# Last image of a vision tower: order of its step, and where the first experts' weights are loaded

## The chip, the cores and the metric

One core of a Trainium2 chip runs the whole program in one launch. The metric is the device time of that launch in microseconds (us). The kernel before takes 3260.22 us (median of 3 runs, 3258.9 to 3266.69). The engines are TensorE (PE, with its weight loads as PEld), VectorE (DVE), ScalarE (ACT), GpSimd (POOL) and SyncE (SP, which here only issues DMAs).

## The reference, cut to what matters

```python
h = tok(x, z, pos_enc)                 # patches -> 64 images x 196 tokens x 192, hyperbolic position sum
h = concat([cls_tok, h])               # 197 tokens per image
h = h + attn(layernorm(h))             # 8 heads, and two chained group attentions
h = h + moe(layernorm(h))              # below
# moe, over all T = 64*197 tokens, E = 128 experts, K = 6, CAP = 192
sig = sigmoid(x @ Wg.T); choice = sig + e_bias
topk_idx = top_k(choice, 6); topk_w = 2.5 * sig[topk_idx] / sum(sig[topk_idx])
# each expert takes its first CAP tokens in token order, the rest are dropped
xb = x[token_buf]                      # (E, CAP, 192)
g, u = split(xb @ W_gate_up)           # (E, CAP, 464) each
routed = scatter_add((silu(g) * u) @ W_down * w)
shared = (silu(x @ Wsg) * (x @ Wsu)) @ Wsd     # hidden width 928
return routed + shared
```

## The kernel before, in words

The program has three blocks: `embed` (patches to tokens, in 8 tiles), `layer` (one image at a time: attention, router, shared feed-forward, dispatch) and `experts` (one expert at a time). Between two blocks all engines meet. The order of the work is written out by hand: each engine has its own program, and engines wait for each other on semaphores.

**`layer`** is a pipeline over steps s = 0 to 65. A step does attention for image s, the normalisation, router and feed-forward of image s - 1, and the last product (`down_part`), the output and the dispatch of image s - 2. So step 64 (`s == IMAGES`) has no attention: it has the feed-forward of image 63 and the end of image 62. Step 65 has only the end of image 63. In the feed-forward of a step:

- TensorE turns the normalised rows (`turn_rows`), makes the router's `logits`, eight chunks of the hidden layer (`ffn_chunk`, 10 matmuls each, in banks 5 and 6 by turns), and, at the end of the step, `counts`: products of the 0/1 mask of chosen experts with a triangular matrix and with ones, which give each token's place in its expert. `counts` writes bank 5 (`BF`), so it waits until the gates have read the chunks there.
- ScalarE splits the rows in a high and a low half (`split_rows`), fills the token's expert weights into its row (`fill_weights`), takes `exp` of the logits (`route_exp`) and `tanh` of each chunk.
- VectorE takes the reciprocals (`sigmoid`, four pieces), adds the bias, finds the six best (`best_choices`, `strike`, `fill_mask`), gates the chunks (`chunk_gate`), reads the counts (`place_tokens`) and, one step later, computes the weights (`weigh`) and the slots (`choose_slots`, pieces 0 to 3). `outputs` adds the shared part and frees the buffer for the store.
- GpSimd sends each row to its six slots in HBM (`dispatch`, L780 to L793): 12 indirect DMAs per image, behind the weights and the slots of that image. Image 62 is dispatched in step 64, image 63 after the last step. `norm2_apply` writes a row buffer (`xrow`) again two steps later and waits for the dispatch that read it.
- SP loads the tokens of image s + 2 and stores the output of image s - 2 (L718 to L763), all in one queue in order.

**`experts`** keeps the rows of 8 experts (`e_xb`, 240.8 KB each) and the weights of 4 (`e_w`: 464 and 232 KB in two DMAs, `e_wd`: 336 and 12 KB in two DMAs) in buffers. SP issues rows and weights of experts 0, 1 and 2, the first half of the weights of 3, and the rows of 3 to 6 (L1628 to L1633), then one expert's loads per step. ScalarE and VectorE split the weights in two halves of 16 bits each (L1707 to L1710, L1752 and L1753), TensorE turns the rows (L1662), does the up product in two halves (L1654) and the down product (L1688), and GpSimd adds the result rows to the output in HBM (L1810). At the end the two partial outputs are merged by one DMA.

## Time and profile before

| | |
|---|---|
| median of 3 runs | 3260.22 us |
| the profiled execution | 3281.51 us, its span 3279.8 us |
| mean granted TensorE clock | 0.976 of 2.4 GHz |
| TensorE, weight loads busy | 3061.0 us (93%), 2831.8 us (86%) |
| VectorE, ScalarE, GpSimd busy | 2415.5 (74%), 1818.3 (55%), 1398.2 us (43%) |
| last instruction of `layer` before the seam | 2367.5 us |
| first DMA issue of `experts` | 2370.15 us |
| merge of the two outputs issued, the last instruction | 3228.51 us |

The span runs from the first to the last instruction. The page cuts it in 40 slices of 82 us. All stretches and instructions below are in microseconds from the start of the span. A row of the timeline gives the start, the duration, the engine, the line, the operation, what it writes and reads, how many there are, and in brackets how long the engine sat idle before it and what ended that. A window row gives for each engine the busy time and the number of instructions, then the granted clock of TensorE as a part of the full one, the busy share of the DMA engines and the GB/s that they moved.

### The profile page before, as it was taken

The numbers are of one execution on the slowest core, as the hardware profiler recorded it, in microseconds if no ns is written. First come the engines' busy times: TensorE is split into PE (matmuls) and PEld (weight loads), VectorE is DVE, ScalarE is ACT, GpSimd is POOL, SyncE is SP. The second block draws the span as 40 slices with busy tenths as digits, with TensorE's granted clock in tenths as the row PEclk, the third lists the DMA queues.
The fourth block names the chain that finished last, engine by engine and source line by source line (L and its number), as shares of the span: only waits on it lengthen the run. The fifth ranks groups of instructions, "written<-read, shape, count | busy, mean of one in ns | idle before, by whom it ended". The sixth has DMA issues, their size and how long they took to land. (4 is left out here: it accounts for less than half of the span.)

```text
span 3279.8 us, 86201 instructions
## 1 busy us (share of the span) xinstructions
PE 3061.0 (93%) x30520; PEld 2831.8 (86%) x30520; DVE 2415.5 (74%) x6465; ACT 1818.3 (55%) x4696; POOL 1398.2 (43%) x1393
## 2 busy tenths in 40 slices
PE   6999599999999999999999999999599999999992
PEld 6999388888888988888888888888599999999992
DVE  4667388788888888888888878878477776677771
ACT  3666356555555555555555655655255555555551
POOL 1222235445445445445445444544434444444441
PEclk9999699999999999999999999999899999999996
DMA  8759931000000000000000000000199999999996
GB/s 190 192 151 275 278 122 39 19 17 19 16 13 17 15 12 16 15 11 15 14 11 13 14 11 12 13 11 8 30 226 221 217 194 199 206 209 211 220 211 129
DMA packets 228474, 312.80 MB, mean 95 GB/s; under 512 B 70966, under 2 KB 170139, under 8 KB 223682
## 3 DMA queue, kind: packets, MB, share of 16 engines
q1 hardware_dynamic: 154018, 272.51, 36.4%
q0 software_dynamic: 74384, 39.33, 6.4%
q8 instruction: 45, 0.74, 0.1%
q14 instruction: 27, 0.22, 0.0%
HBM read 231.22 MB, written 186.24 MB: 127 GB/s over the span
## 5 line engine op out<-in xcount | busy, mean ns | idle before, releaser
L790 POOL DMA_INDIRECT xdisp<-xrow,slot x768 | 753.7, 981 | 248.3 <-issue 226.8
L1014 PE MATMUL PS<-k_wsd,inter 116*99 116x192 f32 x2048 | 379.1, 329 | 0.1
L1688 PE MATMUL PS<-e_wd,e_inter 116*96 116x192 f32 x2048 | 354.3, 326 | 0.5 <-DVE e_inter L1766 0.5
L1688 PEld LDWEIGHTS PS<-e_wd,e_inter 116*96 116x96 f32 x2048 | 322.8, 163 | 0.9 <-DVE e_inter L1766 0.8
L1014 PEld LDWEIGHTS PS<-k_wsd,inter 116*99 116x99 f32 x2048 | 322.0, 167 | 1.0 <-DVE inter L1447 0.3
L1810 POOL DMA_INDIRECT out<-e_yb,e_tokn x128 | 192.1, 1501 | 262.9 <-DMA out<-e_yb,e_tokn 163.1
L1810 POOL DMA_INDIRECT out_h<-e_yb,e_tokn x128 | 190.5, 1488 | 213.2 <-issue 98.9
L1654 PE MATMUL PS<-e_x1h,e_w1h 128*116 128x192 f16 x1024 | 255.3, 249 | 24.0 <-DVE e_w2hl L1753 23.6
L1752 DVE SCALAR_TENSOR_TENSOR e_w1l<-e_w,e_w1h 128x464 f16<-128x464 f32 x256 | 164.1, 641 | 154.2 <-ACT e_w2hl L1709 153.4
L1197 ACT ACTIVATE tanh<-PS 116x198 f32<-116x198 f32 x512 | 171.6, 335 | 190.3 <-PE PS L818 190.3
L818 PE MATMUL PS<-f_x1h,k_ws1h 128*116 128x198 f16 x1024 | 257.8, 252 | 3.1 <-DVE inter L1447 1.9
L818 PE MATMUL PS<-f_x2lh,k_ws2hl 128*116 128x198 f16 x1024 | 254.2, 248 | 0.0
L818 PE MATMUL PS<-f_x2h,k_ws2hl 128*116 128x198 f16 x1024 | 254.0, 248 | 0.0
L818 PE MATMUL PS<-f_x1h,k_ws1l 128*116 128x198 f16 x1024 | 253.8, 248 | 0.0
L818 PE MATMUL PS<-f_x1l,k_ws1h 128*116 128x198 f16 x1024 | 253.5, 248 | 0.0
L1726 ACT ACTIVATE e_act<-PS 116x384 f32<-116x384 f32 x256 | 123.7, 483 | 233.2 <-PE PS L1654 232.2
L1654 PE MATMUL PS<-e_x2lh,e_w2hl 128*116 128x192 f16 x1024 | 252.6, 247 | 0.0
L1654 PE MATMUL PS<-e_x2h,e_w2hl 128*116 128x192 f16 x1024 | 252.4, 246 | 0.0
L1654 PE MATMUL PS<-e_x1h,e_w1l 128*116 128x192 f16 x1024 | 252.3, 246 | 0.0
L1654 PE MATMUL PS<-e_x1l,e_w1h 128*116 128x192 f16 x1024 | 252.1, 246 | 0.0
L775 POOL TENSOR_TENSOR rstd<-ve,k_mhalf 99x2 f32<-99x2 f32 x64 | 77.0, 1203 | 406.5 <-DVE ve L1276 406.5
L1380 DVE TENSOR_REDUCE peak<-PS 99x8 f32<-99x1576 f32 x128 | 230.1, 1797 | 25.6 <-PE PS L917 25.6
(253 smaller groups left out, 9138.9 us busy)
## 6 DMA issues: line engine op xcount, KB each, us to landing
e_w<-in_L_ffn_W_gate_up SPq DMA_DIRECT2D x128, 464.0 KB, 6.6
e_wd<-in_L_ffn_W_down SPq DMA_DIRECT2D x128, 336.0 KB
ximg<-in_x SPq DMA_DIRECT2D x24, 1568.0 KB
e_xb<-xdisp SPq DMA_DIRECT2D x128, 240.8 KB, 15.1
e_w<-in_L_ffn_W_gate_up SPq DMA_DIRECT2D x128, 232.0 KB, 16.3
xdisp<-empty SPq DMA_DIRECT2D x5, 3852.0 KB, 43.3
xdisp<-xrow,slot POOLq DMA_INDIRECT x768
xdisp<-zeros SPq DMA_DIRECT2D x1, 11556.0 KB, 46.5
```

The source lines that it names most:

```text
L775: nc.gpsimd.tensor_tensor(rstd1[:], ve1[:], t["mhalf"][:], ALU.pow).then_inc(rstd1_ready, 1)
L790: nc.gpsimd.indirect_dma_start(xdisp[:, :], bass.IndirectOffsetOnAxis(slot[0:rows, p, tile, k:k + 1], 0), xrow[0:rows, p, tile, :], None, ...
L818: ins = mm(dst, l, r, start=(n == 0), stop=(n == len(pairs) - 1))
L1014: ins = mm(PS[0:ROWS, BF + 1, tile * DIM:(tile + 1) * DIM], cols(inter[:, j, :], tile), t["wsd"][:, j, :], start=(j == 0), stop=(j == SCHU ...
L1197: nc.scalar.activation(tanh[:, j % 2, :], PS[0:ECHUNK, BF + j % 2, 0:PADDED], ACT.Tanh, scale=0.5 / SPLIT).then_inc(tanh_ready, 1)
L1380: V.tensor_reduce(peak[:, :, blk, :, HEAD_DIM].rearrange("p t h -> p h t"), PS[0:ROWS, 0:QUAD, 0:2 * PADDED].rearrange("p h (t k) -> p h t ...
L1654: ins = mm(dst, l, r, start=(n == 0), stop=(n == len(pairs) - 1))
L1688: ins = mm(PS[0:HALF, BY, tile * DIM:(tile + 1) * DIM], inter[:, b % 2, j, s], wd[:, b % DEEP, j, :], start=(j == 0), stop=(j == ECHUNKS - 1))
L1726: nc.scalar.activation(act_g[:, m], PS[0:ECHUNK, BG + m, 0:2 * CAP].rearrange("p (j s) -> p j s", j=2), ACT.Silu, scale=1.0 / SPLIT).then_ ...
L1752: V.scalar_tensor_tensor(pair(w1l, p, m), pair(w1, d, m), SPLIT, pair(w1h, p, m), ALU.mult, ALU.subtract)
L1810: nc.gpsimd.indirect_dma_start((out, out2)[b % 2][0:NTOK], bass.IndirectOffsetOnAxis(tokn[:, b % DEEP, tile:tile + 1], 0), yb[:, b % DEEP, ...
```

## The change: what it does

1. The step `s == IMAGES` has an order of its own on TensorE, ScalarE and VectorE. The router of image 63 comes before its feed-forward: logits, exponential, then two chunks, then `counts`, which writes bank 0 and does not wait for the gates; then the other six chunks. VectorE does all four slot pieces of image 62 before `outputs`, and the weights, the row's token numbers and the four slot pieces of image 63 in this step, before the gates of chunks 2 to 7. ScalarE fills the weights of image 63 between tanh 1 and tanh 2. Step 65 keeps the down product, `outputs` and the store. GpSimd's program is unchanged.
2. The weight buffers of the experts and their eight semaphores are made before `layer`, in memory beside that of `layer`, and the 14 weight DMAs that SP issued at the start of `experts` are issued by SP in step 3 of `layer`, behind the load of image 5 and ahead of the store of image 1. At the start of `experts` SP issues the rows of experts 0 to 6 alone.

```diff
@@ layer, SP: step @@
+                if isinstance(s, int) and s == 3:
+                    load_up, load_down = weight_loads(sp, ew, Wgu, Wd)
+                    for e in range(DEEP - 1):
+                        load_up(e, e)
+                        load_down(e, e)
+                    load_up(DEEP - 1, DEEP - 1)
                 if down:
                     store(s - 2, par)
@@ layer, TensorE: counts @@
-            def counts(s):
+            def counts(s, bank=BF):
                 pe.wait_ge(mask_ready, s)
-                pe.wait_ge(inter_ready, SCHUNKS * s - 1)
+                if bank == BF:
+                    pe.wait_ge(inter_ready, SCHUNKS * s - 1)
...
@@ layer, TensorE: step @@
+                if isinstance(s, int) and s == IMAGES:
+                    down_part(s, 0)
+                    project(s)
+                    down_part(s, 1)
+                    turn_rows(s, par)
+                    for part in (2, 3, 4):
+                        down_part(s, part)
+                    logits(s)
+                    ffn_chunk(s, 0)
+                    ffn_chunk(s, 1)
+                    counts(s, LAST)
+                    for j in range(2, SCHUNKS):
+                        ffn_chunk(s, j)
+                    return
@@ layer, ScalarE: step @@
+                if isinstance(s, int) and s == IMAGES:
+                    turned_rows(s)
+                    split_rows(s)
+                    fill_weights(s - 2, par)
+                    route_exp(s)
+                    chunk_tanh(s, 0)
+                    chunk_tanh(s, 1)
+                    fill_weights(s - 1, 1 - par)
+                    chunk_tanh(s, 2)
...
+                    return
@@ layer, VectorE: step @@
+                if isinstance(s, int) and s == IMAGES:
+                    weigh(s - 2)
+                    fill_rows(s - 2, par)
+                    hidden_rows(s, parf)
+                    choose_slots(s - 2, par, 0)
+                    norm2_stats(s, parf)
+                    norm2_apply(s, half_f, parf)
+                    for piece in (1, 2, 3):
+                        choose_slots(s - 2, par, piece)
+                    low_rows(s)
+                    outputs(s, half, par)
+                    sigmoid(s, 0)
+                    sigmoid(s, 1)
+                    chunk_gate(s, 0)
+                    sigmoid(s, 2)
+                    sigmoid(s, 3)
+                    best_choices(choose(s))
+                    fill_mask(strike(s))
+                    chunk_gate(s, 1)
+                    place_tokens(s, LAST)
+                    row_chain = Steps(dve, c_row, N_ROW * (s - 1))
+                    weigh(s - 1)
+                    fill_rows(s - 1, 1 - par)
+                    for piece in range(4):
+                        choose_slots(s - 1, 1 - par, piece)
+                    chunk_gate(s, 2)
...
+                    return
+                if isinstance(s, int) and s > IMAGES:
+                    outputs(s, half, par)
+                    return
@@ experts, SP @@
-            for e in range(DEEP - 1):
-                load_rows(e, e)
-                load_up(e, e)
-                load_down(e, e)
-            load_up(DEEP - 1, DEEP - 1)
-            for e in range(DEEP - 1, LOOP - 1):
+            load_up, load_down = weight_loads(sp, ew, Wgu, Wd)
+            for e in range(LOOP - 1):
                 load_rows(e, e)
@@ program @@
+        ew = tuple(ctx.enter_context(nc.sbuf_tensor(k, v, fp32)) for k, v in (
+            ("e_w1", [FIRST, DEEP, 2, KIND]), ("e_w2", [REST, DEEP, 2, KIND]), ("e_wd", [ECHUNK, DEEP, ECHUNKS, DIM])))
+        ew += tuple([ctx.enter_context(nc.semaphore(f"{k}{b}")) for b in range(DEEP)] for k in ("w_in", "d_in"))
```

`weight_loads` holds the functions `load_up` and `load_down` of the kernel before, word for word.

## Rows read from the trace of the kernel before

**Rows 1.** The page: TensorE busy, in tenths, in 40 slices of the span.
```profile
PE   6999599999999999999999999999599999999992
```

**Rows 2.** Windows around the seam: busy time of each engine, clock, DMA share, GB/s.
```profile
2320.00:2335.00 15.00, 10.34 (x52) 9.02 (x50) 5.85 (x23) 3.05 (x10) 1.78 (x3) 0.77 0.04 11
2352.00:2370.00 18.00, 0.00 (x0) 0.00 (x0) 0.00 (x0) 0.00 (x0) 11.71 (x12) 0.58 0.06 11
2370.00:2380.00 10.00, 0.87 (x4) 0.56 (x4) 2.11 (x5) 1.93 (x5) 0.00 (x0) 0.50 0.92 229
```

**Rows 3.** Timeline of GpSimd, the dispatches of images 62 and 63.
```profile
2333.62 1.05 POOL L790 DMA_INDIRECT xdisp<-xrow,slot  x1 [9.81 <-DVE slot L1367]
...
2352.45 0.99 POOL L790 DMA_INDIRECT xdisp<-xrow,slot  x1 [3.51 <-DVE slot L1367]
...
2366.55 0.96 POOL L790 DMA_INDIRECT xdisp<-xrow,slot  x1 [0.30 <-issue]
```

**Rows 4.** Timeline of SP: last store of `layer`, first load of `experts`.
```profile
2351.79 0.36 SPq L733 DMA_DIRECT2D out_h<-obuf  x1
2370.15 0.34 SPq L1615 DMA_DIRECT2D e_xb<-xdisp  x1
```

**Rows 5.** Timeline of TensorE at the start of `experts`.
```profile
2380.60 0.90 PE L1662 MATMUL PS<-k_ident,e_xb 96*128 96x96 f32 x4 [6.25 <-DMA e_xb<-xdisp]
...
2384.88 0.41 PE L1654 MATMUL PS<-e_x1h,e_w1h 128*116 128x192 f16 x1 [0.18 <-DVE e_w2hl L1753]
...
2396.65 0.55 PE L1662 MATMUL PS<-k_ident,e_xb 96*128 96x96 f32 x4 [2.90 <-DMA e_xb<-xdisp]
```

**Rows 6.** Timeline of ScalarE: the first split of weights.
```profile
2377.57 0.59 ACT L1709 ACTIVATE e_w1h<-e_w 128x464 f16<-128x464 f32 x1 [2.32 <-DMA e_w<-in_L_ffn_W_gate_up]
```

**Rows 7.** Windows over the experts' stage.
```profile
2400.00:2625.00 225.00, 225.00 (x2164) 223.88 (x2163) 173.78 (x361) 131.43 (x326) 106.40 (x72) 1.00 1.09 222
2625.00:3025.00 400.00, 378.51 (x3551) 367.06 (x3550) 280.76 (x593) 226.00 (x532) 176.78 (x119) 1.00 1.04 203
3025.00:3200.00 175.00, 172.96 (x1664) 170.89 (x1663) 132.13 (x277) 102.11 (x249) 83.13 (x55) 1.00 1.05 217
```

**Rows 8.** Timeline of VectorE in step 64.
```profile
2332.50 0.16 DVE L1367 TENSOR_SCALAR slot<-best 99x16 uint32<-99x16 f32 x1
...
2341.34 0.43 DVE L1304 TENSOR_TENSOR choice<-sig,k_ebias 99x256 f32<-99x256 f32 x1
...
2343.62 0.36 DVE L1322 TENSOR_SCALAR mask<-struck 99x256 bf16<-99x256 f32 x1
...
2345.28 0.43 DVE L1346 TENSOR_TENSOR place<-PS,taken 99x256 f32<-99x256 f32 x1
...
2345.95 0.42 DVE L1330 TENSOR_TENSOR wraw<-sig,mask 99x256 f32<-99x256 f32 x1
...
2349.26 0.28 DVE L1365 MAX8 best<-code 99x8 f32<-99x128 f32 x1
```

**Rows 9.** Timeline of ScalarE in step 64.
```profile
2327.14 0.70 ACT L1107 ACTIVATE xrow<-wraw,winv 99x128 f32<-99x128 f32 x2
...
2334.80 0.42 ACT L1193 ACTIVATE elog<-elog 99x256 f32<-99x256 f32 x1
```

**Rows 10.** Timeline of TensorE in steps 64 and 65.
```profile
2324.57 0.92 PE L979 MATMUL PS<-k_ident,xrow 99*128 99x99 f32 x4 [3.04 <-DVE xrow L1432]
2325.29 6.15 PE L1014 MATMUL PS<-k_wsd,inter 116*99 116x192 f32 x20
...
2345.39 5.44 PE L1014 MATMUL PS<-k_wsd,inter 116*99 116x192 f32 x32
```

**Rows 11.** Timeline of SP in step 3: end of the load of image 5.
```profile
441.51 0.38 SPq L727 DMA_DIRECT2D hin<-hseq  x1
```

**Rows 12.** Window at the end of the dispatch of image 0.
```profile
454.00:456.00 2.00, 1.91 (x20) 1.91 (x21) 1.70 (x6) 0.98 (x4) 0.82 (x1) 1.00 0.41 126
```

**Rows 13.** Timeline of VectorE: the row buffer written again in step 3.
```profile
462.26 0.67 DVE L1432 TENSOR_SCALAR xrow<-h,mv,rstd 99x192 f32<-99x192 f32 x2
```

More of the change, by code:

```diff
@@ L25 @@
 FIRST, REST = 128, 64
+KIND, DEEP, EVEN = EHID, 4, 112
 SPLIT = 16.0
@@ L565, in embed, with layer @@
     ctx.close()
-def layer(nc, PS, t, cls_tok, hseq, xdisp, out, out2):
+def layer(nc, PS, t, ew, Wgu, Wd, cls_tok, hseq, xdisp, out, out2):
     ctx = ExitStack()
@@ L689, in layer @@
     BH, BF, BL = 4, 5, 7
+    LAST = 0
     def tiles(bank, rows, width, used=None):
@@ L1017, in down_part @@
                     ins.then_inc(down_ps, 1)
-            def counts(s):
+            def counts(s, bank=BF):
                 pe.wait_ge(mask_ready, s)
-                pe.wait_ge(inter_ready, SCHUNKS * s - 1)
+                if bank == BF:
+                    pe.wait_ge(inter_ready, SCHUNKS * s - 1)
                 tri, ones = t["tri"], t["ones"]
                 first, second = mask[:, 0, :], mask[0:ROWS - 1, 1, :]
-                product(PS[0:ROWS, BF, 0:EXPERTS], [(tri[:], first)])
-                product(PS[0:ROWS, BF, EXPERTS:2 * EXPERTS], [(ones[:], first), (tri[0:ROWS - 1, :], second)])
-                product(PS[0:ROWS, BF, 2 * EXPERTS:3 * EXPERTS],
+                product(PS[0:ROWS, bank, 0:EXPERTS], [(tri[:], first)])
+                product(PS[0:ROWS, bank, EXPERTS:2 * EXPERTS], [(ones[:], first), (tri[0:ROWS - 1, :], second)])
+                product(PS[0:ROWS, bank, 2 * EXPERTS:3 * EXPERTS],
                         [(ones[:], first), (ones[0:ROWS - 1, :], second)]).then_inc(count_ps, 1)
@@ L1202, in step @@
             def step(s, half, par, att, ffn, last=False, down=True):
+                if isinstance(s, int) and s == IMAGES:
[7 more added lines that the diff above has]
+                    chunk_tanh(s, 2)
+                    chunk_tanh(s, 3)
+                    chunk_tanh(s, 4)
+                    chunk_tanh(s, 5)
+                    chunk_tanh(s, 6)
+                    chunk_tanh(s, 7)
+                    return
                 if att:
@@ L1215, in step @@
                     split_rows(s)
-                if down:
+                if down and not (isinstance(s, int) and s > IMAGES):
                     fill_weights(s - 2, par)
@@ L1339, in fill_rows, with place_tokens @@
                 assert row_chain.n == N_ROW
-            def place_tokens(s):
+            def place_tokens(s, bank=BF):
                 link = ffn_chain.link
                 dve.wait_ge(count_ps, s)
-                link(V.tensor_tensor(place[:], tiles(5, ROWS, EXPERTS), both(taken[:]), ALU.add))
-                V.tensor_tensor(taken[:], taken[:], PS[0:ROWS, 5, 2 * EXPERTS:3 * EXPERTS], ALU.add
+                link(V.tensor_tensor(place[:], tiles(bank, ROWS, EXPERTS), both(taken[:]), ALU.add))
+                V.tensor_tensor(taken[:], taken[:], PS[0:ROWS, bank, 2 * EXPERTS:3 * EXPERTS], ALU.add
                                 ).then_inc(count_used, 1)
@@ L1535, in layer, with weight_loads, load_up, load_down @@
     ctx.close()
-def experts(nc, PS, t, Wgu, Wd, xdisp, out, out2):
+def weight_loads(sp, ew, Wgu, Wd):
+    w1, w2, wd, w_in, d_in = ew
+    dn = Wd.rearrange("e (j p) d -> e p j d", p=ECHUNK)
+    def load_up(e, b):
+        up = Wgu[bass.ds(e, 1)].rearrange("e p (k f) -> (e p) k f", k=2)
+        sp.dma_start(w1[:, b], up[0:FIRST]).then_inc(w_in[b], 16)
+        sp.dma_start(w2[:, b], up[FIRST:DIM]).then_inc(w_in[b], 16)
+    def load_down(e, b):
+        down = dn[bass.ds(e, 1)].rearrange("e p j d -> (e p) j d")
+        for some in (slice(0, EVEN), slice(EVEN, ECHUNK)):
+            sp.dma_start(wd[some, b], down[some]).then_inc(d_in[b], 16)
+    return load_up, load_down
+def experts(nc, PS, t, ew, Wgu, Wd, xdisp, out, out2):
     ctx = ExitStack()
@@ L1545, in sem @@
         return ctx.enter_context(nc.semaphore(name))
-    KIND, DEEP, LOOP, EVEN = EHID, 4, 8, 112
-    w1 = sb("e_w1", [FIRST, DEEP, 2, KIND])
-    w2 = sb("e_w2", [REST, DEEP, 2, KIND])
-    wd = sb("e_wd", [ECHUNK, DEEP, ECHUNKS, DIM])
+    LOOP = 8
+    w1, w2, wd, w_in, d_in = ew
     xb = sb("e_xb", [HALF, LOOP, 2, XCOLS])
@@ L1563, in experts @@
     yb = sb("e_yb", [HALF, DEEP, 2, DIM])
-    w_in = [sem(f"w_in{b}") for b in range(DEEP)]
-    d_in = [sem(f"d_in{b}") for b in range(DEEP)]
     x_in = [sem(f"x_in{b}") for b in range(LOOP)]
@@ L1858, in program @@
               hseq, xdisp, out)
-        layer(nc, PS, t, cls_tok, hseq, xdisp, out, out2)
-        experts(nc, PS, t, Wgu, Wd, xdisp, out, out2)
+        ew = tuple(ctx.enter_context(nc.sbuf_tensor(k, v, fp32)) for k, v in (
+            ("e_w1", [FIRST, DEEP, 2, KIND]), ("e_w2", [REST, DEEP, 2, KIND]), ("e_wd", [ECHUNK, DEEP, ECHUNKS, DIM])))
+        ew += tuple([ctx.enter_context(nc.semaphore(f"{k}{b}")) for b in range(DEEP)] for k in ("w_in", "d_in"))
+        layer(nc, PS, t, ew, Wgu, Wd, cls_tok, hseq, xdisp, out, out2)
+        experts(nc, PS, t, ew, Wgu, Wd, xdisp, out, out2)
 _INS = ["x", "cls_tok", "L0_tok_z", "L0_tok_pos_enc", "L0_attn_w_qkv", "L0_attn_w_g0", "L0_attn_w_g1",
```

15 lines of the change are left out of this document (6 added, 9 removed).

## The prediction

> **What bounds the kernel now.** Read the 40 slices of the page first. TensorE is at 9 tenths nearly everywhere; the dips are in the first slice, the fifth, the 29th and the last [rows 1]. The diff touches nothing that runs in the other three, so the dip in the 29th (2296 to 2378 us) is where its effect has to lie. Next, busy time by stretch around it [rows 2]: from 2352 to 2370 us TensorE, VectorE and ScalarE do nothing, and only GpSimd works. From 2370 to 2380 the DMA engines are nearly full while TensorE has 0.87 us of work. The instructions in order say why. The last image's 12 indirect DMAs leave GpSimd from 2352.45 to 2367.51 (2366.55 plus 0.96) [rows 3], and the experts' first load is issued at 2370.15, 2.64 us behind [rows 4]. Then TensorE waits for rows twice, 6.25 and 2.90 us [rows 5], and ScalarE 2.32 us for weights [rows 6]. So the seam is bounded first by the path router, slots, dispatch, and then by the experts' first transfers. Inside the experts, TensorE loses nothing of the first 225 us, 22 of the next 400 and 2.0 of the last 175, with the DMA engines full in all three [rows 7].
>
> **Change 1: the router in front of the feed-forward (step 64).** Times are those of the profiled execution.
>
> Image 62's dispatch. Its slots were converted at 2332.50, behind `outputs`, and the dispatch began at 2333.62, 0.96 us after that instruction's end [rows 3, 8]. All inputs of piece 3 were there earlier, so in the new order it runs before `outputs`. What is late next are the weights: `fill_weights` starts at 2327.14 and takes 0.70 us [rows 9]. With the same 0.96 us the dispatch starts at 2328.8. Twelve issues take 15.06 us (2352.45 to 2367.51) [rows 3], so GpSimd is free at 2343.9.
>
> Image 63's slots. The exponential now follows the logits at once, not behind a tanh. The "plus one" ended at 2335.22 [rows 9]; I put it 1.07 us earlier, at 2334.15 (the tanh waited for chunk 0, the exponential does not). Then on VectorE: four reciprocals of 0.46 to 0.55 us and one gate pair (0.68) between them, 2.7 us, to 2336.9; choice 0.57, the maxima 0.6, strike and mask about 1.6 (the starts of choice and mask lie 2.28 apart with a gate of 0.65 between) [rows 8], to 2339.1. Counts follow on TensorE and `place` at 2339.7 to 2339.9 (TensorE has room, below). From `place` to the first multiplication of the weights took 0.67 us, and from there to the end of the last maximum 3.59 us (2345.95 to 2349.54) [rows 8]. Before, the conversion then waited for `outputs` until 2351.34; now it follows: slots at 2344.3. Image 63's dispatch therefore starts at 2345.2 and takes 15.06 us [rows 3]: GpSimd ends at 2360.3, not 2367.5. **The term is -7.2 us.** It can't be much more, since the two dispatches back to back from 2328.8 last until 2359.2 (-8.3). If the dozen handovers in this chain cost 0.1 us more each than I allow, it is -6.
>
> What it adds: TensorE has nothing between chunk 1 (ends about 2335.1) and the counts (2339.1), and the gates of chunks 2 to 7 wait on VectorE until the slots are out at 2344.3. Six chunks of some 1 us with their gates then end near 2351.4 (an estimate from the gates' 0.7 us and the start at 2344.3), the 32 down matmuls take 5.44 us [rows 10], and from their end to the end of the last store's issue it was 1.32 us (2350.83 to 2352.15) [rows 4, 10]: 2358.2. If a store's end costs the same 2.64 us as the last dispatch, this path would let the experts start at 2360.8, GpSimd's at 2362.9. The cover is 2 us thick, no more.
>
> The added waits: `fill_weights(63)` stands in front of tanh 2 on ScalarE and waits for VectorE's `winv` until about 2341.8, so tanh 2 is at 2342.8; nobody wants it before VectorE is done with the slots at 2344.3. The counts in bank 0 wait for the mask alone, and bank 0 is not used by anyone at that step.
>
> **Change 2: weights loaded in step 3.** At the experts' start seven row loads stand alone. Before, three weight loads (about 1 MB each) and a fourth in part stood between them. ScalarE was free at 2375.25 and waited to 2377.57 [rows 6]; TensorE's second transposes waited for rows until 2380.60 and its second half of expert 0 began at 2384.88 [rows 5]. New, counted from the first load: rows of expert 0 as before, ScalarE splits the weights at 5.1, VectorE ends its part at 7.7, TensorE's first half runs from 7.7 to 10.9 at the low clock (3.2 us, as before), the second half starts at 10.9 against 14.73. That is -3.8. The wait of 2.90 for the fourth rows goes too (seven row loads are 1.7 MB, 7.4 us at the 229 GB/s of 2370 to 2380 [rows 2], all landed by 11), and 0.3 of small waits behind it. **The term is -7.0 us.** If rows were late all the same, as little as -2.3 (ScalarE's wait alone); the most is -9.1 (6.25 + 2.90 less 0).
>
> Does a head start reach the end? From 2400 to 2625 TensorE is full beside full DMA engines, and after it is not [rows 7]. The buffers are four experts deep in both kernels, and nothing but the start has changed, so a lead is used up within the four and the later loss of TensorE repeats, shifted. I count 0 (bounds below).
>
> What step 3 pays. The weights are 14 DMAs on SP's queue, 3.9 MB, put behind load(5), whose last issue ends at 441.9 [rows 11]; at 229 GB/s they take 17 us, until some 459. The store behind them in the same queue is due with `outputs` of step 3, later than xrow is written at 462.26 [rows 13]. GpSimd's dispatch of image 0 runs at the same time: its last data move in the 2 us from 454 at 126 GB/s with the engines 0.41 busy [rows 12], and xrow's buffer is written again at 462.26 [rows 13]. That leaves 6 us. If the dispatch gets none of the engines until 459, its 1.3 MB take 5.7 us more and end at 465: 3 us late, paid in full by TensorE, which has no idle time there. If it gets half, nothing. I take +1, bounds 0 and +5.
>
> Here a rule of the Trainium skill bears on the case. The trace shows at no place a dispatch beside a full SP queue, only the 6 us of cover [rows 12, 13]. "DMA: Bandwidth & Descriptors", section "Queues, rings and completion order", says that each DMA engine takes turns between the queues that have work, a packet at a time. By it the dispatch is slowed but not stopped, and the sum would have +0 to +2 here; without it, +3. My +1 stands by the bounds alone.
>
> **The sum.** -7.2 -7.0 +1.0 = -13.2 us. On the profiled execution, 3281.5 us (span 3279.8 and 1.7 around it), that is 3268.3. The profiled execution is 21 us above the median of the runs, 3260.2; both terms lie in one seam that every run has, so I carry the difference over: **3247 us**.
>
> **Rivals.**
> A. *The clock falls a second time and the store path ends last.* For it: in step 64 TensorE waited 3 us before the row transposes at 2324.57, and the stretch from 2320 shows a mean granted clock of 0.77 [rows 2]; 20 down matmuls took 6.15 us there, 32 took 5.44 later at full clock [rows 10], that is 0.31 against 0.17 us each (1.2 and 2.4 GHz). The gap in front of the counts is 4 us. Against: the chunks behind it keep TensorE half busy for 5 us before the down matmuls. Price: 32 times 0.14 = 4.4 us on the down matmuls and up to 3 on the chunks; with 2 us of cover, the seam ends up to 5 us later: -8, 3252 us.
> The Trainium skill, "TensorE: Matmul & The Clock Gate", section "What's actually happening", makes the slow clock the default that only activity lifts; by it the gap before the counts brings the slow clock again. The trace agrees for the gap before 2324.57.
> B. *The lead is swallowed.* The experts' stage is limited by transfers and not by TensorE, so the -7.0 of change 2 is given back by the time that the stage ends. For it: the DMA engines are at their full share even where TensorE is full [rows 7]. Against: where they are the limit, TensorE must idle, and for 225 us it doesn't. -6, 3254 us.
> C. *Slower.* The stretch in which weights come too late begins at once and lasts to the end. Its loss is 5.4% (22 of 400 us) [rows 7]; over the other 400 us that is 22 less the 2 already lost, +20, and with -13.2 the kernel ends at +7, 3267 us; slower from the point where the stretch is 13 us of loss, 240 us, longer. The point from which it decides: the experts' loads fall behind TensorE when a weight lands later than the four-expert lead. For it: the cover is thin, as the DMA engines have no room left in the good stretch. Against: bytes, order and depth of these loads are unchanged, and the start has fewer in the queue.
> D. *The weights gain nothing because rows are the late part*, and step 3 costs its 5: -7.2 -2.3 +5 = -4.5, 3256 us.
> E. *More*: the later loss shrinks with the cleaner start, by 10 of its 24 us: -23, 3237 us.
>
> **How the numbers follow.** Forecast 0.60, A 0.16, B 0.08, C 0.05, D 0.04, E 0.07. A measurement of this kernel can tell 0.3%, 9.8 us, from no change. The forecast is faster nearly always (0.58 of 0.60), A in 0.06 of its 0.16, E always, and 0.04 is left for B and D together; this makes faster 0.75, same 0.20, slower 0.05 (C). The range 3237 to 3256 leaves C out and a little at the lower end; the forecast's own is 3243 to 3251, from -17.4 (no cost in step 3, both terms at their larger end) to -9.
>
> **What would show it.** In the changed profile: image 62's dispatch starts some 5 us earlier than before counted from the start of step 64, and image 63's follows it with at most 1 to 2 us between; no engine but GpSimd is idle for more than about 5 us before the experts' first load; TensorE's down matmuls of step 65 take 5.4 us (9.8 shows A). ScalarE waits for no weight of experts 0 to 3, and TensorE's second half of expert 0 starts 11 us behind the first load; no wait for rows follows. In step 3 the wait before xrow is written shows the collision's price. Wrong would be a first load of the experts less than 5 us earlier from step 64, or a stage from there to its last matmul that is not 6 us shorter than before.

## The result, and the profile after

The changed kernel takes 3236.38 us (median of 4 runs, 3229.51 to 3237.28), the kernel before beside it 3263.45 us (4 runs, 3258.9 to 3266.69): a ratio of 0.9918, 95% interval 0.9895 to 0.9942. That is 27 us, where 13 were forecast: faster, as forecast, but twice as much, and the median lies 0.6 us below the forecast range of 3237 to 3256 us. In a second measurement (`changed, again` in the table below) the ratio is 0.9892. The profiled executions are 44.3 us apart (3281.51 and 3237.24 us, spans 3279.8 and 3235.6), because the first profile of the kernel before is a long execution of it.

The page of the changed kernel: TensorE's slices, the queue of SP (packets, MB, share of 16 engines over the span), and SP's row loads (KB each, median us from issue to landing).

```profile
PE   6999499999999999999999999999979999999992
...
q1 hardware_dynamic: 154018, 272.51, 32.6%
...
e_xb<-xdisp SPq DMA_DIRECT2D x128, 240.8 KB, 5.0
```

The same two lines on the page of the kernel before:

```profile
q1 hardware_dynamic: 154018, 272.51, 36.4%
...
e_xb<-xdisp SPq DMA_DIRECT2D x128, 240.8 KB, 15.1
```

The dip of the 29th slice has become a 7 in the 30th [rows 1]. But the other two lines say more: the same packets and the same megabytes took 3.8 points of the span less of engine time, and rows land in a third of the time.

Windows of the changed kernel, for [rows 2] and [rows 7]. The stage of the experts starts with its first load at 2367.18.

```profile
2320.00:2335.00 15.00, 11.68 (x74) 10.51 (x72) 9.21 (x32) 3.66 (x11) 3.77 (x5) 0.89 0.01 0
...
2349.40:2367.20 17.80, 8.00 (x60) 7.28 (x58) 3.45 (x9) 1.18 (x4) 11.72 (x12) 0.90 0.06 12
2367.00:2377.00 10.00, 4.28 (x24) 3.65 (x25) 4.00 (x9) 5.14 (x11) 0.00 (x0) 0.50 0.67 175
2397.00:2622.00 225.00, 225.00 (x2165) 223.84 (x2164) 173.61 (x362) 131.09 (x324) 112.44 (x73) 1.00 0.90 219
2622.00:3022.00 400.00, 400.00 (x3853) 397.99 (x3851) 308.65 (x642) 233.05 (x576) 198.83 (x128) 1.00 0.90 219
```

In the 400 us in which TensorE was busy for 378.51 before [rows 7] it now loses nothing, and the DMA engines move 219 GB/s at a share of 0.90, where they moved 203 at 1.04. (The profile's figure for this share can go over 1.) This is the part that the prediction did not have.

**The seam.** The two dispatches of the changed kernel on GpSimd (image 62 from 2333.92, image 63 from 2349.46), for [rows 3]:

```profile
2333.92 1.05 POOL L800 DMA_INDIRECT xdisp<-xrow,slot  x1 [5.03 <-ACT xrow L1133]
...
2349.46 0.99 POOL L800 DMA_INDIRECT xdisp<-xrow,slot  x1 [0.31 <-issue]
...
2363.57 0.96 POOL L800 DMA_INDIRECT xdisp<-xrow,slot  x1 [0.30 <-issue]
```

SP, for [rows 4]:

```profile
2359.94 0.36 SPq L737 DMA_DIRECT2D out_h<-obuf  x1
2367.18 0.81 SPq L1704 DMA_DIRECT2D e_xb<-xdisp  x2
```

VectorE, for [rows 8]; the first line is the end of the step before, which serves as a common mark:

```profile
2323.52 0.41 DVE L1387 TENSOR_TENSOR place<-PS,taken 99x256 f32<-99x256 f32 x1
...
2330.60 0.17 DVE L1408 TENSOR_SCALAR slot<-best 99x16 uint32<-99x16 f32 x1
...
2342.98 0.42 DVE L1387 TENSOR_TENSOR place<-PS,taken 99x256 f32<-99x256 f32 x1
...
2347.25 0.17 DVE L1408 TENSOR_SCALAR slot<-best 99x16 uint32<-99x16 f32 x1
```

In the kernel before that mark lay at 2318.44. From it to the first load were 51.71 us, and are 43.66: 8.05 us less. (Over all profiles of this study the six with the new order of step 64 have 43.4 to 44.5 us; of the eight with the old order six have 51.7 to 51.8, one 50.23, and the second profile of the kernel before 48.66.) TensorE in the changed kernel, for [rows 10], with the counts between:

```profile
2330.37 4.65 PE L1024 MATMUL PS<-k_wsd,inter 116*99 116x192 f32 x20
...
2342.45 0.26 PE L828 MATMUL PS<-mask,k_tri 99*99 99x128 bf16 x1 [3.62 <-DVE mask L1363]
...
2353.54 5.44 PE L1024 MATMUL PS<-k_wsd,inter 116*99 116x192 f32 x32 [1.22 <-DVE inter L1488]
```

TensorE at the start of the experts, for [rows 5]; the second transposes wait for VectorE's work on the first, and no longer for rows:

```profile
2370.21 0.87 PE L1737 MATMUL PS<-k_ident,e_xb 96*128 96x96 f32 x4 [11.23 <-DMA e_xb<-xdisp]
2372.78 0.87 PE L1737 MATMUL PS<-k_ident,e_xb 96*128 96x96 f32 x4 [1.70 <-DVE e_x2lh L1834]
2374.46 0.41 PE L1729 MATMUL PS<-e_x1h,e_w1h 128*116 128x192 f16 x1 [0.81 <-DVE e_w2hl L1828]
```

**Where the 44.3 us between the profiles are.** Up to the mark the changed kernel is 5.1 us later, a difference that was there before any edited line had run (SP's store of image 0 at 437.65 before and 442.80 after) and that the other runs show in both directions. The seam gives 8.05. From the first load to the start of the last down product it was 849.4 us and is 808.1: 41.3. The merge behind it takes 49.7 us in both. So the stage of the experts holds nearly all, and only 6.6 us of it lie in its first 30 us (TensorE busy there for 16.99 us before, for 23.61 after). That is confirmed by a fixed point in the work: VectorE's row-number conversion for expert 3 starts 44.7 us behind the first load before and 37.4 after, 7.3 us earlier (6.5 against the second profile of the kernel before).

**The new sign.** What SP waited for in the stage, from the list of waits (us in total, times, longest) of the kernel before:

```profile
SPq L1619 <- DVE e_w2hl L1753: 30.6, 32, 2.0
...
ACT e_w1h L1709 <- DMA e_w<-in_L_ffn_W_gate_up: 117.9, 70, 2.7
```

and of the changed kernel, whose list has no wait of ScalarE for weights at all:

```profile
SPq L1622 <- DVE e_w2hl L1828: 408.0, 124, 6.6
```

After the change SP waits until a weight buffer comes free for each of the 124 experts whose weights it loads in this stage: the buffers are full. Before, it waited so 32 times, and for less than a tenth of the time: most buffers were free already, and the loads for them stood in the queue. I call that queue heaped, and the other shallow.

### The profile page after: what moved, and what is told of

The parts are those of the page before. It is cut to its first block and busy times, and to the rows that moved or that the text cites. A ratio compares the mean times of both kernels' runs of the same rounds, so it can differ in the third digit from the quotient of the medians.

```text
span 3235.6 us, 86200 instructions
## 1 busy us (share of the span) xinstructions
PE 3048.7 (94%) x30520; PEld 2831.0 (87%) x30520; DVE 2420.2 (75%) x6465; ACT 1806.7 (56%) x4696; POOL 1414.3 (44%) x1393
## 3 DMA queue, kind: packets, MB, share of 16 engines
q1 hardware_dynamic: 154018, 272.51, 32.6%
## 5 line engine op out<-in xcount | busy, mean ns | idle before, releaser
L1885 POOL DMA_INDIRECT out_h<-e_yb,e_tokn x128 | 197.6, 1544 | 219.5 <-issue 178.6
L1885 POOL DMA_INDIRECT out<-e_yb,e_tokn x128 | 199.7, 1560 | 200.7 <-DVE e_yb L1852 129.1
L355 PE MATMUL PS<-zw,patchT 128*112 128x192 f32 x1344 | 238.2, 327 | 1.0 <-issue 0.6
```

What stands on the lines that cost most here:

```text
L355: ins = nc.tensor.matmul(PS[0:TROWS, bank, (w % 2) * DIM:(w % 2 + 1) * DIM], patchT[:, w % 2, k, :], zw[:, k, :], start=(k == 0), stop=(k ...
L1885: nc.gpsimd.indirect_dma_start((out, out2)[b % 2][0:NTOK], bass.IndirectOffsetOnAxis(tokn[:, b % DEEP, tile:tile + 1], 0), yb[:, b % DEEP, ...
```

## The experiments

Medians are over all runs of a kernel, the ratio is to runs of the kernel before on the same chip. The last four columns are from the profiled execution: DMA share and TensorE's busy time in 400 us from 130 us behind the first load, the median time from the issue of a row load to its landing, and the time from the first load to the start of the last down product. The profiled execution need not be a typical one: that of e4 is the longest of its twelve, that of `before, again` the shortest.

| kernel | median us (range, runs) | ratio (95%) | share | TensorE of 400 | rows land us | stage us |
|---|---|---|---|---|---|---|
| before, first profile | 3263.45 (3258.9 to 3266.69, 4) | 1 | 1.06 | 384.64 | 15.1 | 849.4 |
| before, again | 3266.27 (3250.72 to 3277.09, 12) | 1.0023 (0.9999 to 1.0047) | 1.05 | 395.72 | 14.1 | 824.4 |
| changed | 3236.38 (3229.51 to 3237.28, 4) | 0.9918 (0.9895 to 0.9942) | 0.90 | 400.00 | 5.0 | 808.1 |
| changed, again | 3232.5 (3228.74 to 3233.04, 6) | 0.9892 (0.9863 to 0.992) | 0.89 | 400.00 | 5.0 | 808.2 |
| e1 router only | 3259.15 (3241.48 to 3269.06, 12) | 0.9984 (0.9962 to 1.0007) | 1.07 | 389.44 | 14.6 | 835.8 |
| e2 weights only | 3238.29 (3237.07 to 3238.93, 6) | 0.9928 (0.9902 to 0.9954) | 0.89 | 400.00 | 5.0 | 808.3 |
| e3 drain by SP | 3274.45 (3256.15 to 3288.22, 12) | 1.0029 (1.0007 to 1.0052) | 1.08 | 387.19 | 14.6 | 844.3 |
| e4 changed + backlog | 3250.56 (3235.31 to 3277.09, 12) | 0.9958 (0.9932 to 0.9984) | 1.06 | 378.54 | 14.7 | 852.7 |
| e6 held start | 3265.18 (3258.23 to 3267.02, 12) | 0.9997 (0.9977 to 1.0017) | 0.89 | 400.00 | 5.0 | 834.6 |
| e7 before, paced | 3249.46 (3240.06 to 3269.05, 10) | 0.995 (0.9926 to 0.9974) | 1.05 | 399.15 | 6.1 | 819.8 |
| e8 changed, paced | 3232.29 (3231.08 to 3233.13, 6) | 0.9895 (0.9867 to 0.9923) | 0.90 | 400.00 | 4.9 | 808.1 |
| e9 before, one stop | 3264.41 (3256.96 to 3268.0, 12) | 1.0013 (0.9995 to 1.0032) | 0.88 | 400.00 | 5.1 | 834.0 |
| e10 changed, one burst | 3254.55 (3245.57 to 3272.01, 12) | 0.9983 (0.9956 to 1.0011) | 1.07 | 397.06 | 14.4 | 824.7 |
| e11 weights, then rows | 3263.15 (3259.37 to 3266.03, 8) | 1.0009 (0.9982 to 1.0036) | 0.89 | 400.00 | 4.9 | 830.4 |

### One part alone: e1 and e2

e1 is the changed kernel whose weights are loaded where the kernel before loads them (the buffers stay where the change put them); e2 is the kernel before with the loads in step 3 only.

```diff
 e1, SP
-                if isinstance(s, int) and s == 3: ... the 14 weight loads
+            for e in range(DEEP - 1):        # at the start of experts
+                load_rows(e, e); load_up(e, e); load_down(e, e)
...
```

> The changed kernel with its new order of step 64, but the 14 weight DMAs issued at the start of the experts' stage again, between the rows, as in the kernel before (the buffers stay beside the layer's). Theory Q (a full queue at the start of the stage stays full and makes the stage slow): the seam's 7 to 8 us alone, ratio 0.997 to 0.998; in the profile SP's queue is busy for 98 to 100% of 16 engines from start to end of the stage, and TensorE loses some 10 to 25 us in it. Theory P (memory: where the layer's tensors lie, or that the buffers lie outside, makes the difference): nearly the whole gain, ratio 0.992. Theory N (the 41 us of the two profiles are mostly chance of one execution, the parts are as predicted, 7 and 7): ratio 0.998.

> The kernel before with the weights loaded in step 3 alone; step 64 in its old order. Theory Q: 7 us at the start of the stage and all that TensorE lost later, some 18 to 20 us against the timed runs, ratio 0.994; the queue at 82% as in the changed kernel, no wait for a weight. Theory P: the same or up to 0.992. Theory N: 7 us, ratio 0.998.

e2's window of 400 us, then e1's:

```profile
2498.66:2898.66 400.00, 400.00 (x3850) 397.97 (x3849) 308.61 (x642) 233.03 (x576) 198.82 (x129) 1.00 0.89 219
```

```profile
2488.16:2888.16 400.00, 389.44 (x3673) 380.25 (x3672) 293.52 (x613) 231.72 (x553) 183.23 (x124) 1.00 1.07 211
```

The router's order is worth 0.16%, a little less than the 0.2 to 0.3% expected (interval from 0.38% gained to 0.07% lost, or 12 us to -2), which holds the 8.05 us of the profile; the weights' order 23.5 us (0.72% of 3264; 15 to 32), of which 6.6 lie in the first 30 us. From the mark to the first load e1 takes 43.36 us and e2 51.80. So the surplus belongs to the weights, and not to where their buffers lie: e1 has the same buffers and the old loss.

### Emptying or filling the queue at the start: e3, e4, e6

e3 is the kernel before, in which SP sends nothing more until all opening loads up to the fourth expert's first half have landed. e4 is the changed kernel, with 14 more weight loads (3.9 MB, into memory that nobody reads) behind the opening rows; SP waits for them only at its very end. e6 is the kernel before, in which TensorE starts when all opening loads have landed.

```diff
 e3, SP, ahead of step 0
+            for b in range(LOOP - 1): sp.wait_ge(x_in[b], 16)
+            for b in range(DEEP): sp.wait_ge(w_in[b], 32)
 e4, SP, behind the seven row loads
+            14 x sp.dma_start(spare buffers, weights of the last experts)
 e6, TensorE, ahead of turn_slots(0, 0, 0)
+            for b in range(LOOP - 1): pe.wait_ge(x_in[b], 16)
+            for b in range(DEEP): pe.wait_ge(w_in[b], 32)
+            for b in range(DEEP - 1): pe.wait_ge(d_in[b], 32)
```

> The kernel before with 11 waits on SP: it issues the loads of the start as before and then waits until the rows of experts 0 to 6 and the up weights of 0 to 3 have landed, before it issues anything for expert 4. Nothing is moved. Theory Q: the queue is empty once, some 25 us behind the first issue, and stays shallow: 82% instead of 100%, the later loss of TensorE gone, ratio 0.994 to 0.997 (a few us may be lost while it drains). Theory P: no gain, 1.000. Theory N: no gain or a loss of a few us, since the loads of experts 4 and 5 start later.

> The changed kernel with 14 more DMAs at the start of the experts' stage, behind the rows: the weights of the last four experts into spare memory that nobody reads, the same 3.9 MB as the kernel before has there. Theory Q: the queue is full again and stays at 98 to 100% for long; TensorE loses 10 to 25 us later, ratio 0.995 to 0.998 against the kernel before. Theory P: all of it is kept but for some late rows at most, 0.992. Theory N: 0.996, no difference in the stage.

> The kernel before with the waits on TensorE and not on SP: TensorE starts no expert until all loads of the start have landed (rows 0 to 6, up weights 0 to 3, down weights 0 to 2), so no engine frees a buffer and SP sends nothing before the queue is empty. The waits in e3_drain_first only gathered three experts' loads into a second heap. Theory Q2 (a heap of two to three experts' loads in the queue at any time keeps itself alive, since transfers from a heaped queue take more engine time; an empty start stays empty): some 15 us lost at the start (landing of 5.6 MB, 25 us, instead of 10), then the queue at 82% and no wait for weights: 849.8 us from the first load to the end of TensorE becomes 808 + 4 + 15 = about 827 in the profile; ratio 0.994 to 0.998, and a narrow spread of runs (under 4 us). Theory R (what matters is that the weights of experts 0 to 3 are not moved in this stage, or which order they come in): slower than before by 15 us, 1.004 to 1.005, the queue at 98%.

e3 did not do what it was made for. While SP waited, TensorE went on, and SP then sent three experts' loads within 7.5 us. SP's timeline in e3, first and last rows of that burst, and a down load some 50 us later. Its two issues take 5.63 us, where in the burst they took 1.02 to 1.55; from one expert to the next the figure grows (1.42, 1.77, 2.26, 2.78, 3.29). I read this as the queue taking no more until something in it is done:

```profile
2398.32 0.35 SPq L1619 DMA_DIRECT2D e_w<-in_L_ffn_W_gate_up  x1
...
2405.85 0.32 SPq L1615 DMA_DIRECT2D e_xb<-xdisp  x1
...
2454.40 5.63 SPq L1625 DMA_DIRECT2D e_wd<-in_L_ffn_W_down  x2
```

A drain that stops only the sender makes a new heap: 0.29% slower, where 0.3 to 0.6% faster was expected, and all signs of the heap are there. e4 turns the changed kernel into a heaped one by a one-time addition that costs some 17 us of transfers (3.9 MB at the 229 GB/s of [rows 2]), and the loss lasts: in the window of 400 us that begins 130 us behind the first load TensorE is still without work for 21 (378.54 busy, in a long execution). e6 is the counterproof: nothing in flight when the work begins, and from there the signs are those of the changed kernel. It was expected to be 0.2 to 0.6% faster and is not (0.9997): it costs as much as it saves, since TensorE stands for 29 us behind the first load and the stage takes 834.6 us where 827 were expected.

### The heap in mid-stage, both ways: e9 and e10

```diff
 e9, kernel before, TensorE, step 7 of the experts
+                if at(e, 7):
+                    pe.wait_ge(x_in[5], 32); pe.wait_ge(w_in[2], 96); pe.wait_ge(d_in[1], 96)
 e10, changed kernel, SP, step 4 of the experts
+                if at(e, 4):
+                    sp.wait_ge(y_sb, 6)
```

> Kernel before, with one stop in mid-stage: in step 7 of the experts TensorE waits until the rows of expert 13 and the weights of 10 and 9 (down) have landed, so that SP, which is paced by TensorE's results, can send next to nothing and the heap of outstanding loads drains once. Theory 'the heap feeds itself and an emptied queue stays shallow': one idle time of TensorE of some 10 to 25 us in step 7, and behind it full TensorE, queue share near 82%, no wait for weights, rows landing in 5 us; time = before less the 24 us (11 to 34) of later loss plus the stop with the slow clock behind it, some 15 to 26: 3250 to 3268. Rival 'what counts is the start of the stage, or where the buffers lie': the later loss remains beside the stop: queue share 97%, rows landing in 15 us, 3275 to 3290.

> Changed kernel, with SP held once: at step 4 of the experts it waits until TensorE has delivered the results of expert 5, and then sends some three experts' loads in one burst. No byte is added. Theory 'a heap, however it comes about, keeps itself': from the burst on the queue share rises to 94% or more, rows land in 10 to 15 us, TensorE waits for weights again, and the time rises from 3233 to 3245 to 3265 with a wide spread over the runs. Rival 'only the opening heap of 3.9 MB behind the dispatch does it, and a burst of 3 MB drains by itself': TensorE loses 5 to 8 us at the burst and nothing after; 3238 to 3242, share 82 to 84%.

> The kernel before, again: a second profile of the unchanged kernel, to see whether its heap (share 97.5%, rows landing in 15.1 us) is there in another execution too, and how much of the 18 us by which its first profiled execution is over the median lies in the experts' stage. Theory: same share within 3 points; TensorE's loss in the stage differs from the first profile's 41 us by as much as the span does.

All of TensorE's waits for a DMA in e9 from 2400 to 3200 us, and its window of 400 us:

```profile
PE PS L1662 <- DMA e_xb<-xdisp: 13.7, 1, 13.7
```

```profile
2500.18:2900.18 400.00, 400.00 (x3847) 398.00 (x3846) 308.48 (x643) 233.18 (x577) 199.02 (x129) 1.00 0.88 218
```

One stop of 13.7 us, and the heap of the kernel before is gone for the 760 us that are left. The kernel as a whole gains nothing by it (1.0013): the stop costs what the heap would have cost. SP in e10: the load before its one pause, the first behind it, and the down load that ends the burst; then its window:

```profile
2392.83 0.32 SPq L1704 DMA_DIRECT2D e_xb<-xdisp  x1
2411.55 0.35 SPq L1622 DMA_DIRECT2D e_w<-in_L_ffn_W_gate_up  x1
...
2419.83 4.07 SPq L1628 DMA_DIRECT2D e_wd<-in_L_ffn_W_down  x2
```

```profile
2491.07:2891.07 400.00, 397.06 (x3786) 391.14 (x3785) 305.46 (x634) 236.13 (x567) 186.03 (x126) 1.00 1.07 218
```

No byte was added, SP paused once for 18 us, and behind it the share is 1.07 and rows land in 14.4 us. Of the changed kernel's gain (ratio 0.9892) no clear part is left (0.9983, interval 0.9956 to 1.0011), and the runs spread over 26 us instead of 4. Explanations by the start of the stage, by addresses or by the code of the loop fail on these two runs: each adds nothing but waits in a single step.

The second profile of the kernel before is heaped like the first (its 400 us have a share of 1.05 against 1.06), but lost far less: the stage takes 824.4 us against 849.4, 25 of the 31 us between the two spans. The heap is there both times; how much TensorE loses by it varies. Windows of 10 us in the second profile show one loss as it comes about:

```profile
2590.00:2600.00 10.00, 10.00 (x107) 9.97 (x106) 7.60 (x17) 5.57 (x15) 4.17 (x3) 1.00 1.09 225
2600.00:2610.00 10.00, 10.00 (x93) 9.94 (x92) 8.07 (x17) 5.35 (x13) 5.12 (x4) 1.00 1.09 206
2610.00:2620.00 10.00, 10.00 (x100) 9.97 (x98) 7.27 (x16) 6.43 (x16) 4.21 (x3) 1.00 1.05 213
2620.00:2630.00 10.00, 9.61 (x92) 9.24 (x90) 7.02 (x14) 5.50 (x14) 4.24 (x4) 1.00 0.99 184
2630.00:2640.00 10.00, 8.99 (x86) 8.75 (x87) 7.46 (x18) 5.98 (x15) 2.83 (x3) 1.00 0.90 189
```

The rate of the full queue falls first, from 225 to 206 and 213 GB/s with the engines at 1.05 to 1.09, and TensorE loses time 10 to 20 us later, when the late loads are due. Full buffers should cover such a dip; no run shows a full queue's dip beside full buffers, so this is argued and not shown. In the first profile the dip was long: over its 400 us the full queue delivered 206 GB/s on average, less than the 219 that a full TensorE uses up.

### A pace for SP: e7 and e8

```diff
 e7 (kernel before) and e8 (changed kernel), SP, ahead of load_rows(e + 7)
+                    after, slot = ahead(q, b, LOOP - 2)
+                    sp.wait_ge(x_in[slot], 16 * (after + 1))
```

> The kernel before with one wait more per expert on SP: it issues the rows of expert e + 7 only when those of e + 6 have landed, so that no more than about one expert's loads (1.3 MB) are in the queue. Theory Q2: the heap of the start is gone after a few experts and does not come back, queue at 82 to 85%, at most a few waits for weights at the start; ratio 0.993 to 0.997, narrow spread. Theory R: no gain or a loss, 1.000 to 1.005, since the pace takes lead away.

> The changed kernel with the same wait. Theory Q2: as the changed kernel, ratio to it 1.000 (0.992 to the kernel before), since its queue is shallow already. Theory R: the same or a little slower.

> The changed kernel again, for its spread and against the weights alone (e2_weights_only, 0.9928): the seam's 8.0 us that its profile shows against the kernel before should make it 0.9903 to 0.992 to the kernel before. Theory Q2: spread of its runs under 10 us against 36 us of the kernel before.

With the pace the kernel before wins about half of what the whole change does (16 us by the ratio, 9 to 24; 13.4 us of weight waits instead of 117.9 and 79.2 in the two profiles of the kernel before), and nothing is left for the pace to win once the queue starts empty: e8 and the changed kernel beside it are 0.2 us apart. Two things that were expected of e7 did not come: its share stayed at 1.05, and its ten runs spread over 29 us. Yet its rows land in 6.1 us, and TensorE loses only 0.85 of the 400 us; of the 11.7 us that its stage is longer than that of the changed kernel, 10.4 are lost before expert 3 is done (47.9 us behind the first load against 37.4). So a high share alone is not the loss; late landing goes with it. `changed, again`, expected at 0.9903 to 0.992, came out at 0.9892, with its interval around the expected values, and with a spread of 4.3 us.

### Is the queue itself so slow? e11 beside e6

```diff
 e11, e6 with SP's opening in another order
-                load_rows(e, e), load_up(e, e), load_down(e, e) by turns
+            weights of experts 0 to 3 (14 loads), then rows of 0 to 6
```

> Kernel before with TensorE held until all opening loads have landed, as in the held start, and SP's opening loads in another order: the 14 weight loads first, then the rows of experts 0 to 6, so that each kind goes through the queue by itself while no engine computes. Read from windows between the first load and the end of the wait. In the held start the mixed loads moved 223 GB/s from 2372 to 2392 us, while in step 3 of the changed kernel the weights beside a dispatch moved 325 GB/s. Theory 'it is the row loads, or their mix with weights, that make the queue slow': the weights alone move 300 GB/s or more and are through 13 us behind the first load, the rows 220 to 250 GB/s behind them, and the hold ends 4 to 7 us earlier than in the held start (28.7 us from first load to the first transposes). Rival 'every load is slower in the experts' stage, or the 325 GB/s were the dispatch's': 215 to 235 GB/s in both parts and the hold as long. The time of the kernel: 3258 to 3266 us by the first, 3265 by the rival; it tells nothing here.

In e6 no engine computes for 29 us while the opening loads run. Its windows:

```profile
2372.00:2377.00 5.00, 0.00 (x0) 0.00 (x0) 0.00 (x0) 0.00 (x0) 0.00 (x0) 0.50 1.07 239
2377.00:2382.00 5.00, 0.00 (x0) 0.00 (x0) 0.00 (x0) 0.00 (x0) 0.00 (x0) 0.50 1.07 232
2382.00:2387.00 5.00, 0.00 (x0) 0.00 (x0) 0.00 (x0) 0.00 (x0) 0.00 (x0) 0.50 1.08 226
2387.00:2392.00 5.00, 0.00 (x0) 0.00 (x0) 0.00 (x0) 0.00 (x0) 0.00 (x0) 0.50 1.06 195
```

A mean of 223 GB/s, with nobody in the way: this is what the full queue delivers, and full TensorE asks for 219 (the windows of 400 us above). The spare is 2%; beside computing engines windows of 100 us in the second profile of the kernel before had 207 to 230. In e11 the weights alone moved 245 GB/s over 11 us, the rows behind them 257 in the last full window of 3 us:

```profile
DMA packets 1949, 2.70 MB, mean 245 GB/s; under 512 B 134, under 2 KB 1506, under 8 KB 1949
...
2391.39:2394.39 3.00, 0.00 (x0) 0.00 (x0) 0.00 (x0) 0.00 (x0) 0.00 (x0) 0.50 1.05 257
```

The first transposes came 25.2 us behind the first load (2398.63 less 2373.39) against 29.1 in e6 (2398.17 less 2369.12). That is 3.8 us, just short of the 4 to 7 expected, and the weights did not reach 300: neither theory holds as it was put. Sending the two kinds by turns took 15% longer, in one profile of each. The 325 GB/s of step 3 are not what weights alone get; a dispatch ran beside them. From where TensorE starts, e11 is a second e6: share 0.89, nothing lost in 400 us.

## Why the prediction was right or wrong

**Change 1, the seam: right.** Forecast -7.2, measured -8.05 from mark to first load, close to the -8.3 that it named as the most. Image 62's dispatch came 4.8 us earlier against the mark (15.18 us behind it before, 10.40 after), exactly as worked out, and it is the weights that release it, as said. Image 63's slots were out at 2347.4, before GpSimd was free at 2349.15, so that the two dispatches stand back to back, where a gap of 1.3 us was forecast; counted from the mark, the slots came 2 us earlier than forecast. The first load is 2.65 us behind the last dispatch. Of rival A the first half came true and the second did not. Behind the gap of 3.62 us before the counts the granted clock did fall to the lower level (0.50 from 2344 to 2346), and about 16 matmuls of chunks 2 and 3 ran at it, 0.17 us apart where those of later chunks are 0.09 apart:

```profile
2344.10 0.37 PE L828 MATMUL PS<-f_x1h,k_ws1h 128*116 128x198 f16 x1
...
2349.03 0.25 PE L828 MATMUL PS<-f_x1h,k_ws1h 128*116 128x198 f16 x1
```

That is some 1.3 us on the chunks. By 2349 the clock was back at the full level, and the 32 down matmuls took 5.44 us, not 9.8. The cover for the store path was 4.2 us (2360.30 against 2364.53), not 2, so the slow chunks cost nothing. One sign was off: TensorE stood idle for 8.2 us before the first load, where at most about 5 were forecast for any engine but GpSimd.

**Change 2, the start: right.** Forecast -7.0; expert 3 is 7.3 us earlier than in the first profile of the kernel before and 6.5 than in the second, and TensorE is busy for 6.6 us more in the first 30 us. The second half of expert 0 started 10.31 us behind the first load; 10.9 was the forecast.

**Step 3: the cost was taken as +1 and is 0.** SP's timeline in the changed kernel, from the store of image 0 to that of image 1 with the first and the last of the 14 loads between:

```profile
442.80 0.31 SPq L736 DMA_DIRECT2D out_h<-obuf  x1
...
447.09 0.37 SPq L1622 DMA_DIRECT2D e_w<-in_L_ffn_W_gate_up  x1
...
455.20 0.49 SPq L1623 DMA_DIRECT2D e_w<-in_L_ffn_W_gate_up  x1
...
473.34 0.34 SPq L736 DMA_DIRECT2D out_h<-obuf  x1
```

30.54 us from store to store; in the kernel before (437.65 and 468.20) it was 30.55. The row buffer is written again at 467.41, 24.61 us behind the first store; before it was 24.61 too (462.26 less 437.65). In both kernels GpSimd's software queue (q0) carries only the dispatch in this stretch. The kernel before behind its dispatch, then the changed kernel while both queues have work, with what q0 moved in the same 6 us:

```profile
456.00:462.00 6.00, 6.00 (x60) 5.96 (x59) 4.57 (x18) 2.43 (x7) 0.72 (x1) 1.00 0.00 0
...
457.00:463.00 6.00, 5.73 (x54) 5.35 (x52) 4.72 (x14) 2.42 (x8) 2.40 (x3) 1.00 1.05 325
q0 software_dynamic: 249, 0.64, 34.7%
```

So the dispatch was slowed but not stopped: its last data moved by 456 before, 18 us behind the store of image 0, and by 465 after, 22 us behind it. The buffer is needed at 24.61, and so the 4 us cost nothing.
That agrees with the rule of the Trainium skill, "DMA: Bandwidth & Descriptors", section "Queues, rings and completion order", that an engine takes turns between the queues that have work: both queues moved data in each window of 3 us from 447 to 465.

**"Does a head start reach the end? ... I count 0": this step failed.** Its term was 0 and measured some 17 us, more than either of the two terms that the sum had. It argued that the buffers are four deep in both kernels, so a lead is used up within the four, and the later loss of TensorE repeats, shifted. The depth is the same, but what fills it is not. In the kernel before the buffers are free and their loads stand in a full queue, which delivers 223 GB/s against the 219 that TensorE uses up. What is outstanding when TensorE begins (in e6 the opening loads needed until 29 us behind the first load, and in the kernel before TensorE begins its products at 11) melts by 4 GB/s if by anything: 18 us at 223 GB/s are 4 MB, which at that spare would take some 1,000 us, longer than the stage. This is an estimate, and it hangs on a small difference of two means; that a heap lasts is shown by e4 and e10, that an emptied queue stays empty by e6, e9 and e11. The changed kernel begins with the weights in place and keeps its buffers full: at 219 GB/s its DMA engines have a share of 0.90, which leaves room. So the lead is not used up. That it is also the cushion that every dip of the rate falls on is argued, not shown. The later loss did not repeat: it went, in e2 and in the changed kernel whole (400.00 of 400). By the medians it is 23.5 less 6.6, 17 us on average; by the profiles it is 41.3 less 6.6, 35, from the first of the kernel before and 16.3 less 6.6, 10, from the second.

The prediction read the sign and took it for its contrary. From [rows 7] it knew 1.09 of DMA share beside full TensorE, for 225 us, and concluded in rival B that transfers are then not the limit. In the kernel before both were near their limit, 2% apart by the figures above. Rival E named what happened, with 10 of 24 us and a chance of 0.07, and without a mechanism. That its time (3237) is within 1 us of the first median is in part luck, since its later loss shrank by 10 us where 17 went. Rivals B and D are refuted by e2, and C by the windows: no late-weights stretch is left at all.

The four terms add up to 8.05 + 6.6 + 0 + 17 = 31.7 us, against 27 us by the medians (19 to 34 by the interval of the ratio) and 35 in the second measurement (0.9892; 26 to 45).

What stays open: why the full queue takes more engine time for the same packets (36.1 to 36.7% of the span in every heaped execution of unchanged bytes but e7's 35.3, 32.1 to 32.6 in every shallow one), and what makes its rate dip to 184 and 206 GB/s in some stretches. The heaped share may be a consequence of waiting inside the queue and no cost by itself; no run here separates the two.

## What to carry to other kernels

When a prefetching queue has a share near 1 beside a busy engine, compare the GB/s that it delivers when full with the GB/s that the engine uses up: where they are within a few per cent, as here, an opening heap can last for the whole stage, and a load taken out of the opening is worth the later loss too. Look at what the sender waits for: here the sender that waited for every buffer had its lead (408 us of waits), the one that seldom waited (30.6 us) had none. A one-time stall of the consumer restored the lead but cost as much as it won (e6, e9); a one-time stall of the sender destroyed it (e3, e10).

## What the runs showed of the hardware

- A queue of loads has two lasting states under one code: about 1.05 to 1.09 of DMA share with rows landing in 14 to 15 us, or 0.88 to 0.90 with 5 us, at 222 and 219 GB/s while TensorE is full. A stop of TensorE of 13.7 us switched it one way, a pause of SP of 18 us the other. A sender paced by landings (e7) gave a third picture: a share of 1.05 with rows landing in 6.1 us.
- SP itself is held by a full queue: the two issues of a down load took 0.8 to 0.9 us in the changed kernel and 2 to 7 us in the heaped one (2600 to 2700 and 2900 to 3000 us of either).
- The full queue moved 223 GB/s with every engine idle (e6), hardly other than beside full TensorE (222); that was weights and rows by turns, and weights alone moved 245 (e11).
- TensorE's granted clock fell to 0.50 while it worked, 0.7 us behind a gap of 3.62 us, and was at 1.00 again when TensorE next worked, behind a pause of 2.18 us.
- The spread of the runs goes with the state: 1.9 to 4.3 us over 6 runs when the stage starts shallow, 6.7 to 11.0 over 8 to 12 runs where the queue is emptied by a stop of TensorE (e6, e9, e11), 26 to 42 us over 10 to 12 runs when it is heaped. Four runs do not tell: the kernel before and the changed one both spread over 7.8 us in the first measurement.
